# Six products ahead of TensorE's first data, and a new order of all steps

## The diff under test

TensorE waits for the tile of ones that GpSimd sets, and then runs six products of it with itself, 128 rows by 512 columns in bf16, into bank 7, ahead of its first listed step. Nothing reads their result. The lists of all compute engines and all uses of banks are replaced by others; the steps themselves stay as they are, and the order of the loads too. Among the first steps, `Qe.0.0` goes from DVE to ACT, between `Ke.0.1` and `Ke.0.0`.

```diff
 ORDER = {
     "PE":
-        "K.0.1.0 K.0.0.0 K.0.0.1 K.0.1.1 Q.0 Q.1 s.0.0 s.0.1 K.1.1.0 K.1.0.0 K.1.1.1 K.1.0.1 V.0 s.1.0 s.1.1 t0.0.1 V.1 "
+        "K.0.0.0 K.0.1.0 K.0.1.1 K.0.0.1 Q.0 Q.1 s.0.0 s.0.1 K.1.1.0 K.1.0.0 K.1.1.1 K.1.0.1 V.0 s.1.0 s.1.1 V.1 t0.0.1 "
...
     "DVE":
-        "qs mk Qe.0.0 Qe.0.1 smax.0.1 smax.0.0 smax.0.2 Ke.1.1 smax.0.3 sn.0.1 Ke.1.0 snp.0.1 sn.0.0 Ve.0 smax.1.0 "
+        "qs mk Qe.0.1 qbs8 smax.0.1 smax.0.0 smax.0.3 Ke.1.1 smax.0.2 sn.0.1 Ke.1.0 Ve.0 sn.0.0 snp.0.1 sn.0.3 smax.1.1 "
...
     "ACT":
-        "Ke.0.0 Ke.0.1 Qe.1.0 Qe.1.1 sexp.0.1 sexp.0.0 sexp.0.3 sexp.0.2 sexp.1.0 sexp.1.1 sexp.1.2 sexp.1.3 WSe.0 o0.0 "
+        "Ke.0.1 Qe.0.0 Ke.0.0 Qe.1.0 Qe.1.1 sexp.0.1 sexp.0.0 sexp.0.3 sexp.0.2 sexp.1.1 sexp.1.0 sexp.1.2 sexp.1.3 "
...
@@
+            w.wait_ge(pool_init, 1)
+            for _ in range(6):
+                mm(bank[7][:, :], onesb[:, :], onesb[:, :].unsqueeze(1).to_broadcast([128, 4, 128]), True, True)
             for name, *key in steps_of("PE"):
```

More of the change, by code:

```diff
@@ L70 @@
 BANKS = (
[12 rows of a table removed]
+    "K.0.0 K.1.0 s.1.3 t0.1.2 k1.1.1.1 W1.0.2 Vp.2.0 S.1.0 q1.0.1.0 S.4.1 Y.0 t1.13.1",
+    "K.0.1 K.1.1 s.1.1 WS.0 Vp.3.1 W1.0.0 W1.0.3 Vp.2.1 k1.0.1.1 Vp.1.1 S.0.1 t1.1.0 t1.0.1 t1.2.1 q1.1.0.1 S.10.0 "
+    "S.12.0 t1.12.0 t1.14.1",
+    "Q.0 V.0 t0.0.1 WS.1 t0.1.3 k1.1.0.0 Vp.0.1 S.1.1 S.2.1 S.4.0 t1.2.0 q1.1.1.1 t1.7.1 S.9.1 t1.11.1 t1.9.1 "
+    "t1.15.1",
+    "Q.1 s.1.0 t0.0.2 t0.1.0 O.0 Vp.3.0 Vp.0.0 W1.1.3 S.0.0 q1.0.1.1 S.5.1 S.7.0 t1.4.1 S.11.1 S.12.1 S.14.1 "
+    "t1.15.0",
+    "s.0.0 V.1 t0.1.1 k1.1.1.0 W1.1.1 q1.0.0.0 S.2.0 t1.3.0 S.6.1 q1.1.0.0 t1.6.0 S.11.0 S.15.0 t1.8.1 S.14.0 "
+    "t1.14.0",
+    "s.0.1 s.1.2 o.0 o.1 y.0 W1.0.1 W2.0 k1.0.1.0 W1.1.2 W2.1 t1.1.1 S.5.0 S.7.1 t1.5.0 t1.6.1 S.8.1 t1.11.0 "
+    "t1.10.0 S.13.0 t1.12.1",
+    "s.0.2 t0.0.3 k1.0.0.1 k1.1.0.1 avg.0 Vp.1.0 S.3.0 avg.1 t1.3.1 q1.1.1.0 t1.4.0 S.10.1 S.8.0 S.15.1 t1.9.0 "
+    "S.13.1 t1.13.0",
+    "s.0.3 t0.0.0 k1.0.0.0 O.1 y.1 W1.1.0 q1.0.0.1 S.3.1 t1.0.0 S.6.0 t1.5.1 t1.7.0 S.9.0 t1.10.1 t1.8.0 Y.1",
 )
```

## The program it belongs to

```python
def _L0_xattn_ref(x, latents, attention_mask, ...):          # per sample: 64 + 64 rows of 256
    h = jnp.concatenate([x, latents], axis=1)
    q = (latents @ q_w + q_b).reshape(b, k_len, NH, DH)       # NH 16, DH 16
    kv = (h @ kv_w + kv_b).reshape(b, p + k_len, NH, DH, 2)
    kmat, v = (kv[..., 0], kv[..., 1])
    attn = jnp.einsum('bkhd,bnhd->bhkn', q, kmat) / DH
    attn = jnp.where(full_mask[:, None, None, :], attn, -jnp.inf)
    attn = jax.nn.softmax(attn, axis=-1)
    attn_out = jnp.einsum('bhkn,bnhd->bkhd', attn, v).reshape(b, k_len, H)
    attn_out = attn_out @ out_w + out_b + residual
    out = rmsnorm(attn_out, postnorm_w)
    return jax.nn.gelu(out @ mlp_w1 + mlp_b1) @ mlp_w2 + mlp_b2 + residual

def _L1_xattn_ref(input, context, gamma, beta, Wq, bq, Wkv, bkv, Wo, bo):   # h 8, c 64, s 256
    xn = (input - mu) * jax.lax.rsqrt(var + EPS) * gamma + beta
    q = jnp.einsum('oc,ncs->nos', Wq, xn) + bq
    kv = jnp.einsum('od,nds->nos', Wkv, context) + bkv
    att = jax.nn.softmax(jnp.einsum('nhqc,nhkc->nhqk', q * scale, k * scale), axis=-1)
    y = jnp.einsum('nhqk,nhkc->nhqc', att, v)
    return input + jnp.einsum('co,nos->ncs', Wo, y) + bo
```

## Where the time went without the edit

| what | before |
|---|---|
| median of 3 (range) | 103.08 us (102.84 to 103.14) |
| profiled execution: its time, its span | 104.13 us, 102.0 us |
| spans of the 8 cores | 99.9 to 102.0 us |
| PE busy (products) | 93.8 us, 92% of the span |
| DVE, ACT, POOL busy | 80.3, 78.9, 57.6 us |
| chain that ended last | PE 67%, DVE 15%, ACT 8%, DMA 6% |

### Its profile

One profiled execution on the slowest core, in us unless ns is written; L12 is line 12 of the kernel. 1 busy time (PEld: TensorE's weight loads), 2 busy tenths in 40 slices (PEclk: granted clock), 3 DMA queues, 4 the chain that ended last, 5 costly groups with the idle time before them and its releaser, 6 DMA issues.

```text
span 102.0 us, 2501 instructions; the slowest of 8 cores (99.9 to 102.0 us)
## 1 busy us (share of the span) xinstructions
PE 93.8 (92%) x940; PEld 76.7 (75%) x940; DVE 80.3 (79%) x179; ACT 78.9 (77%) x279; POOL 57.6 (56%) x68
## 2 busy tenths in 40 slices
PE   0688999999899997999999999999999999999990
PEld 0548987876676996598998889686996777869750
DVE  0007579989989997889999899999898999898201
ACT  5003379999795965397999999999899999996810
POOL 1000595678929899228276996499704492649200
DMA  1979999920000000000000000000000001000001
GB/s 52 223 231 306 296 347 317 331 80 0 6 3 0 0 6 0 0 0 0 0 10 0 0 0 0 10 0 0 0 6 0 0 0 51 6 0 0 0 0 51
DMA packets 1891, 5.95 MB, mean 58 GB/s; under 512 B 212, under 2 KB 472, under 8 KB 1624
## 3 DMA queue, kind: packets, MB, share of 16 engines
q1 hardware_dynamic: 1880, 5.80, 18.9%
HBM read 5.54 MB, written 0.26 MB: 57 GB/s over the span
## 4 chain that ended last, share of the span: by engine, by line
PE 67%; DVE 15%; ACT 8%; DMA 6%; SPq 1%; issue 1%
PE bank L417 50%; PE bank L615 15%; ACT probs L904 8%; DMA wqs<-in_wq 6%; DVE k1l L812 2%; DVE k1h L806 2%; DVE hmh L779 2%; DVE probs L701 2%; PE bank L484 1%; DVE hml L780 1%; DVE yy L719 1%; DVE nm L691 1%; DVE probsT L707 1%; DVE q1l L772 1%; DVE att L686 1%
## 5 line engine op out<-in xcount | busy, mean ns | idle before, releaser
L1065 POOL TENSOR_TENSOR probs<-probs,rs 128x512 f32<-128x512 f32 x25 | 27.4, 1120 | 14.2 <-DVE rs L847 14.2
L986 ACT ACTIVATE probs<-bank,nm 128x256 f32<-128x256 f32 x64 | 29.7, 522 | 0.1
L840 DVE TENSOR_REDUCE nm<-bank 128x2 f32<-128x512 f32 x32 | 20.9, 678 | 0.6 <-PE bank L417 0.4
L986 ACT ACTIVATION_READ_ACCUMULATOR probs<-bank,nm 128x1 f32 x64 | 16.3, 255 | 0.0
L615 PE MATMUL bank<-wvi,probs 128*128 128x128 f32 x128 | 16.2, 278 | 0.0
L615 PEld LDWEIGHTS bank<-wvi,probs 128*128 128x128 f32 x128 | 13.8, 141 | 2.1 <-POOL probs L1065 0.6
L417 PE MATMUL bank<-probsT,Vp 128*64 128x256 f32 x128 | 15.1, 384 | 0.0
L994 ACT COPY probsT<-bank 128x512 f32<-128x512 f32 x25 | 13.5, 613 | 1.7 <-PE bank L615 1.6
L417 PEld LDWEIGHTS bank<-probsT,Vp 128*64 128x64 f32 x128 | 8.7, 137 | 4.7 <-issue 0.5
L904 ACT ACTIVATE probs<-bank,nm 128x128 f32<-128x128 f32 x32 | 11.2, 452 | 0.6 <-DVE nm L691 0.6
L417 PE MATMUL bank<-k1h,q1h 64*128 64x256 f32 x64 | 10.2, 310 | 0.0
(11 more groups left out here) (121 smaller groups left out, 211.4 us busy)
## 6 DMA issues: line engine op xcount, KB each, us to landing
w<-in_w SPq DMA_DIRECT2D x2, 1024.0 KB, 14.7
hk<-in_h SPq DMA_DIRECT2D x3, 256.0 KB, 3.5
wo<-in_wo SPq DMA_DIRECT2D x1, 576.0 KB, 10.5
CX<-in_ctx SPq DMA_DIRECT2D x1, 512.0 KB, 7.5
xq<-in_xq SPq DMA_DIRECT2D x1, 512.0 KB, 9.6
l1w<-in_l1w SPq DMA_DIRECT2D x1, 384.0 KB, 8.8
wvi<-in_wv SPq DMA_DIRECT2D x1, 320.0 KB, 6.4
wqs<-in_wq SPq DMA_DIRECT2D x1, 288.0 KB, 6.3
```

The costliest lines, as they stand in the source:

```text
L840: e.tensor_reduce(nm1[:, ring(i, j), :], bank[place["S", i, j]][:, :].rearrange("p (q t) -> p q t", q=2), AX.X, ALU.max, negate=True).then ...
L986: t = e.activation(probs[:, k, qh, :], bank[place["S", i, j]][:, qh * 256:(qh + 1) * 256], ACT.Exp, bias=nm1[:, k, qh:qh + 1], scale=1.0, ...
L1065: e.tensor_tensor(probs[:, k, :, :], probs[:, k, :, :], rs1[:, k, :].unsqueeze(2).to_broadcast([128, 2, 256]), ALU.mult).then_inc(pool_ste ...
```

## A guess before measuring

TensorE, busy without a gap after 42 us, was taken to set the time; an earlier full pace saves 1.5 to 1.9 us ahead, nothing is taken off at the end, the new order gets 0.1 us: 101.4 us, range 100.5 to 102.9.

## On the chip

The edit saved 1.2% of the run time.

The changed kernel took 102.13 us (median of 8; 101.57 to 102.99) against 103.25 us (median of 8) for the kernel before. The ratio is 0.9878, with a 95% interval of 0.9836 to 0.9920: about 1.25 us less (the two medians alone differ by 1.12 us). The profiled execution of after took 102.33 us; its eight cores spanned 98.6 to 100.5 us. The profiled execution of before, at 104.13 us, lay 0.9 us above the median, so its rows can come later than usual. All ratios and means here leave out the executions in which one die ran longer at a lower clock or the time lay over 1.5% above the kernel's fastest (one of four with nine products, one of six of the changed kernel again, four of ten of the last experiment).

The account below looks back on a forecast made before the run.

Parts of the forecast that it names:

- I give the new order 0.1 us: Whole kernel: the replaced engine lists were credited with 0.1 us, beside 1.5 to 1.9 us gained ahead.
- TensorE should be at full pace before Q: Start-up: products keep TensorE working from 1 us to K's end, so Q runs at 2.4 GHz, not 1.2 GHz.
- 1.8 us less: Q's sixteen records at full pace: 1.95 us instead of 3.78 us.
- way to the other side: Start-up: K ends near 5.5 us, TensorE idles, slows again; 0.3 us cost, 103.4 us; no chance of its own.
- The long stretch shifts whole: After scores, maximum and exponentials: nothing else is awaited, so TensorE's long stretch moves earlier by the full gain ahead.
- The shorter Q can be passed on: Q to scores: ScalarE takes half the Q eviction, evictions end near 10.2 us, scores begin about 1.5 us earlier.

Follow-up runs that it names:

- the last experiment: Changed kernel with split w2s.2 moved back from DVE to GpSimd and w2s.3 again behind GpSimd's hidden-tile step; ratio 0.9989 to the kernel before.

## Afterwards

### Why the time came out inside the range, for a reason that was mostly missed

The forecast was 101.4 us with a range of 100.5 to 102.9; the kernel took 102.13 us (103.25 before). The direction and the range held. The sum behind them did not: it gave 1.5 to 1.9 us to the six products and 0.1 us to the new order, and the runs show nearly the reverse: about 1 us comes with the new order, and nothing to 0.6 us with the products. That the time lay in the range all the same is luck.

**The main cause is the new order.** With the new lists and banks and no products the kernel took 102.01 us against 102.85 us, ratio 0.9896 (0.9860 to 0.9933): by the ratios 1.07 us of the 1.25 us. In the means over its executions it is 0.97 us, in two parts: the slowest core's span is 0.69 us shorter (100.79 to 100.10 us), and the time outside the span 0.28 us (2.15 to 1.87 us). The cause of the second is open, and no term of the forecast had it. With the products and the old lists it took 102.74 us, ratio 0.9978 (0.9945 to 1.0011), not told apart from no change. And with the whole change but one piece of it undone (one split of the MLP's second weight `w2` back on GpSimd, and GpSimd's last split behind its step on a hidden tile) the ratio went back to 0.9989 (0.9947 to 1.0031).

**The failed step: "I give the new order 0.1 us".** What it gains inside the span lies in layer 0's MLP. Before, DVE's cast of a hidden tile took 1.37 us (0.29 us alone) beside a 1.35 us `TENSOR_TENSOR` of GpSimd, and TensorE's later products of the half waited 0.64 us for it. From the MLP's first product (W1) to layer 1's batch statistics took 8.0 us before and 7.15 us after, and the rest of each core, from its second group of eight K records to its end, fell from 88.9 to 88.2 us. Undoing the piece named above made a cast take 1.04 us, the stretch 8.1 us and the rest 89.2 to 89.5 us. That is longer than before, so it shows that the gain needs this piece, and not how much the piece brings by itself. The row that told of this stood in the trace of the kernel before, a cast on the chain of waits that took nearly five times its usual duration, and the forecast did not look there. Half of the new placement is worth nothing by itself: in the kernel before, with GpSimd's last split moved early and DVE's evictions of layer 1's keys (the `k1h` steps) left where they were, the split met DVE's first cast, which took 0.97 us, and the stretch stayed at 7.9 us.

The Trainium skill, SBUF — State Buffer, section "Who interferes with whom", says that VectorE and GpSimd share one pair of SBUF ports as an exclusive lock: whoever starts first keeps it for the whole instruction and the other is blocked, and a cast can be such an instruction. The traces agree: before, the cast ended at 38.54 us, 0.15 us behind the end of GpSimd's instruction at 38.39 us, and on all eight cores of the four kernels with a cast of over 0.9 us (before, the products with the old lists, the split moved early, the piece undone) that cast ended 0.15 us behind a `TENSOR_TENSOR` of GpSimd.

**"TensorE should be at full pace before Q" missed on the slowest core.** Its granted clock printed 1.00 throughout, so the level has to be read from the records: 427 ns from one K record to the next in the slow stretch is the 1.2 GHz level, and the same eight records in 1.99 us are the 2.4 GHz one. After the change core 6 ran its first K group in 1.99 us, but cores 3 and 7 needed 3.78 us and rose only within Q, which took 2.78 and 2.68 us and not 1.95 us. On the slow-rising cores TensorE had stood idle for 0.5 to 0.7 us between the products and the first load; core 6 had stood idle for 0.46 us and ran its first K record at full pace. In the four profiled executions with six products, every core with a pause of at most 0.4 us rose by 6.7 us; with nine products, which reached past the first load, every core rose by 6.9 us. The pause goes with the late rise, but this does not settle that it alone decides. What the time shows is the slowest of eight cores, so a rise that comes early on most of them counts for little.

The Trainium skill, TensorE: Matmul & The Clock Gate, section "What's actually happening", says that half rate is the resting state, that work lifts it, and that the number of slow matmuls differs from run to run for one kernel. The traces agree: without products, the rise came between 6.6 and 12.5 us over the 24 cores of three profiled executions.

**One core of one late execution was taken for all.** The core whose rows the forecast used had the latest rise of its execution: Q took 3.78 us there and 1.95 to 2.96 us on the other seven. The "1.8 us less" was that core's term. Over the eight cores the start of the second K group moved from 11.68 to 11.26 us in the mean, and from 13.12 to 12.26 us on the slowest. Even that compares with an execution of 104.13 us, where the median was 103.25 us. In another kernel with the old lists up to there and no products the second K group started at 11.00 us in the mean and at 11.47 us at the latest, and with the six products added to the old lists at 10.74 us in the mean, so the products brought it forward by only about 0.3 us. The mean span of all cores agrees: 100.22 us without and 99.95 us with the products on the old lists.

**The forecast's way to the other side did not come true.** It let TensorE finish K at full pace, idle over 2 us until the weights of Q land, and fall back to half pace. In the profiled executions with six products five cores idled 1.1 to 1.8 us between the end of K, then at full pace, and Q, and each ran Q at full pace, its records 111 to 112 ns apart from the second on. An idle time of over 2 us did not occur.

**"The long stretch shifts whole" held only down to a floor.** With the products and the old lists the core that reached the second K group first, at 10.10 us, finished its rest in 89.6 us in place of 88.9: the load of layer 1's context (`CX`) landed at 10.84 us, GpSimd split it until 15.3 us, and the chain ran through those steps. An early start is given back there.

**"The shorter Q can be passed on" through the new split of the Q eviction held, with conditions.** From the first score record to the second K group takes 1.12 us with the new lists and 1.42 us with the old ones, with products in both. But with a late rise the new list starts the scores later after Q begins: 10.57 against 7.35 us on one core, while with the old list and a similar rise it was 10.05 against 7.37 us. So the new lists use an early rise, and hardly gain in the head without one. That fits the two measurements of the whole change, 0.9878 and 0.9837, the second with no late rise on any profiled core. How much the products add to the new order lies between nothing and about 0.6 us, and these runs don't fix it.

### What to carry to other kernels

Look in the profile for an instruction that takes several times its usual duration on the chain of waits, and see what the engine sharing its ports does at that moment; moving that other work away can be worth more than a faster start. Read a start-up effect on every core, not only on the slowest. When work is put ahead to raise TensorE's pace, let it reach past the landing of the first data (nine products did, and every core rose early, though their time was not told apart from that of six), and check what else lands too late for the earlier start to be of use.

### What the runs showed of the hardware that was not expected

- A part of the time outside the profiled span changes with the lists. Time less the slowest core's span was 2.14 to 2.18 us in the four kernels where GpSimd splits three of the four pieces of `w2`, and 1.85 to 1.88 us in the kernels where it splits two. It went from 1.87 to 2.14 us on one chip by the experiment that gave one split back to GpSimd and moved another. Within a kernel its standard deviation is 0.04 us at most. What takes this 0.27 us is open: the traces don't reach outside the span.
- The moment at which TensorE's pace rises differs by up to 5.7 us between cores of one execution of the same program (6.8 to 12.5 us in the kernel before).
- The granted clock printed 1.00 in windows in which the records ran at half pace. Where a core's trace has a clock record, it begins only at the rise (at 9.52 us on core 7 of the changed kernel, whose records reach full pace at 9.5 us), so what is printed ahead of that says nothing of the pace.
